# Attention over heads: POOL takes two of eight widths and seven of sixteen heads and adds them in pairs, PE sums the rest

## The diff under test

DVE and POOL split the products of q and k by width instead of by head (DVE 6 of 8 widths, POOL 2), and the products with v by the summed head g (9 and 7) instead of by h. After each of its multiplies POOL adds halves of its own blocks in place: its two widths become one, and six of its seven heads become three. PE then sums 7 width blocks and 13 head blocks of a tile, where it summed 8 and 16. The waits on POOL's product become waits on its add. ACT writes POOL's share of the probabilities for g in 9..15.

```diff
--- before.py
+++ after.py
@@ -2121,7 +2121,8 @@
         oT_all = arena[:, 0:N]
         SCALE = float(1.0 / np.sqrt(np.float32(HD)))
 
-        HQ, HV = 11, 9
+        DQ, GV = 6, 9
+        FOLD = (H - GV) // 2
         PAIRS = TILES // 2
 
         def attention():
@@ -2144,15 +2145,15 @@
             v_of = lambda n: qkv[:, n % 4, 2 * D:3 * D].rearrange("p (g d) -> p g d", d=HD)
             by_head = lambda t: t.rearrange("p (r g) -> p r g", g=H)
 
-            def multiply_qk(eng, n, k, h0, h1):
-                return eng.tensor_tensor(qk[:, n % 2].rearrange("p (d h g) -> p d h g", d=HD, h=H)[:, :, h0:h1],
-                                         q_of(n)[:, :, h0:h1].unsqueeze(3).broadcast_to([P, HD, h1 - h0, H]),
-                                         wide(k).unsqueeze(2).broadcast_to([P, HD, h1 - h0, H]), ALU.mult)
-
-            def multiply_pv(eng, n, p, h0, h1):
-                return eng.tensor_tensor(pv[:, n % 2, :, h0:h1],
-                                         p[:, h0:h1].rearrange("p h g -> p g h").unsqueeze(3).broadcast_to([P, H, h1 - h0, HD]),
-                                         v_of(n).unsqueeze(2).broadcast_to([P, H, h1 - h0, HD]), ALU.mult)
+            def multiply_qk(eng, n, k, d0, d1):
+                return eng.tensor_tensor(qk[:, n % 2].rearrange("p (d h g) -> p d h g", d=HD, h=H)[:, d0:d1],
+                                         q_of(n)[:, d0:d1].unsqueeze(3).broadcast_to([P, d1 - d0, H, H]),
+                                         wide(k)[:, d0:d1].unsqueeze(2).broadcast_to([P, d1 - d0, H, H]), ALU.mult)
+
+            def multiply_pv(eng, n, p, g0, g1):
+                return eng.tensor_tensor(pv[:, n % 2, g0:g1],
+                                         p[:, :, g0:g1].rearrange("p h g -> p g h").unsqueeze(3).broadcast_to([P, g1 - g0, H, HD]),
+                                         v_of(n)[:, g0:g1].unsqueeze(2).broadcast_to([P, g1 - g0, H, HD]), ALU.mult)
 
             def pe_prog(pe):
                 def project(n):
@@ -2165,14 +2166,13 @@
                 def sum_width(n):
                     pair, j = divmod(n, 2)
                     pe.wait_ge(s("product"), n + 1)
-                    if HQ < H:
-                        pe.wait_ge(s("product_pool"), n + 1)
+                    pe.wait_ge(s("folded_qk"), n + 1)
                     if j == 0 and pair >= 1:
                         pe.wait_ge(s("scoresT"), pair)
                     for i in range(2):
-                        for d in range(HD):
+                        for d in range(DQ + 1):
                             last = pe.matmul(ST[:, (2 * j + i) * P:(2 * j + i + 1) * P], qk[:, n % 2, (2 * d + i) * P:(2 * d + i + 1) * P], ident,
-                                             is_transpose=True, start=(d == 0), stop=(d == HD - 1))
+                                             is_transpose=True, start=(d == 0), stop=(d == DQ))
                     last.then_inc(s("width_summed"), 1)
 
                 def turn_scores(pair):
@@ -2186,13 +2186,13 @@
                 def sum_heads(n):
                     b, t = divmod(n, TPB)
                     pe.wait_ge(s("weighted"), n + 1)
-                    if HV < H:
-                        pe.wait_ge(s("weighted_pool"), n + 1)
+                    pe.wait_ge(s("folded_pv"), n + 1)
                     if t == 0 and b >= 2:
                         pe.wait_ge(s("sums"), b - 1)
-                    for g in range(H):
+                    blocks = [*range(GV + FOLD), *range(GV + 2 * FOLD, H)]
+                    for g in blocks:
                         last = pe.matmul(OT[b % 2][:, t * P:(t + 1) * P], pv[:, n % 2, g].rearrange("p h d -> p (h d)"), ident,
-                                         is_transpose=True, start=(g == 0), stop=(g == H - 1))
+                                         is_transpose=True, start=(g == 0), stop=(g == blocks[-1]))
                     last.then_inc(s("heads_summed"), 1)
 
                 def turn_rden(pair):
@@ -2226,8 +2226,7 @@
                     act.wait_ge(s("projected"), n + 1)
                     if n >= 4:
                         act.wait_ge(s("weighted"), n - 3)
-                        if HV < H:
-                            act.wait_ge(s("weighted_pool"), n - 3)
+                        act.wait_ge(s("weighted_pool"), n - 3)
                     act.activation(qkv[:, n % 4, :], QKV[n % 2][:, 0:3 * D], ACT.Copy).then_inc(s("copied"), 1)
 
                 def copy_scores(pair):
@@ -2242,10 +2241,10 @@
                         act.wait_ge(s("weighted"), 2 * pair)
                         act.wait_ge(s("rden"), pair)
                     act.activation(PR[:], shifted[:, pair % 2, :], ACT.Exp, scale=SCALE).then_inc(s("exp"), 1)
-                    if HV < H:
-                        if pair >= 2:
-                            act.wait_ge(s("weighted_pool"), 2 * pair - 2)
-                        act.activation(probs[:, pair % 2, :, HV:H], shifted[:, pair % 2].rearrange("p (t h g) -> p t h g", t=2, h=H)[:, :, HV:H], ACT.Exp, scale=SCALE).then_inc(s("exp_pool"), 1)
+                    if pair >= 2:
+                        act.wait_ge(s("weighted_pool"), 2 * pair - 2)
+                    act.activation(probs[:, pair % 2, :, :, GV:H].rearrange("p t h g -> p (t h) g"),
+                                   shifted[:, pair % 2].rearrange("p (t h g) -> p (t h) g", t=2, h=H)[:, :, GV:H], ACT.Exp, scale=SCALE).then_inc(s("exp_pool"), 1)
 
                 def widen(pair):
                     act.wait_ge(s("rden"), pair + 1)
@@ -2281,7 +2280,7 @@
                     dve.wait_ge(s("projected"), n + 1)
                     if n >= 2:
                         dve.wait_ge(s("width_summed"), n - 1)
-                    multiply_qk(dve, n, QKV[n % 2][:, D:2 * D], 0, HQ).then_inc(s("product"), 1)
+                    multiply_qk(dve, n, QKV[n % 2][:, D:2 * D], 0, DQ).then_inc(s("product"), 1)
 
                 def denominator(pair):
                     dve.wait_ge(s("exp"), pair + 1)
@@ -2295,7 +2294,7 @@
                     if n >= 2:
                         dve.wait_ge(s("heads_summed"), n - 1)
                     p = PR[:, n % 2 * H * H:(n % 2 + 1) * H * H].rearrange("p (h g) -> p h g", h=H)
-                    multiply_pv(dve, n, p, 0, HV).then_inc(s("weighted"), 1)
+                    multiply_pv(dve, n, p, 0, GV).then_inc(s("weighted"), 1)
 
                 def shift(pair):
                     dve.wait_ge(s("scores"), pair + 1)
@@ -2303,8 +2302,7 @@
                     dve.wait_ge(s("top"), pair + 1)
                     if pair >= 2:
                         dve.wait_ge(s("exp"), pair - 1)
-                        if HV < H:
-                            dve.wait_ge(s("exp_pool"), pair - 1)
+                        dve.wait_ge(s("exp_pool"), pair - 1)
                     dve.tensor_tensor(by_head(shifted[:, pair % 2, :]), by_head(SC[:]), top.unsqueeze(2).broadcast_to([P, 2 * H, H]), ALU.subtract).then_inc(s("shifted"), 1)
 
                 def normalise(b):
@@ -2330,19 +2328,25 @@
                     pool.wait_ge(s("copied"), n + 1)
                     if n >= 2:
                         pool.wait_ge(s("width_summed"), n - 1)
-                    multiply_qk(pool, n, qkv[:, n % 4, D:2 * D], HQ, H).then_inc(s("product_pool"), 1)
+                    multiply_qk(pool, n, qkv[:, n % 4, D:2 * D], DQ, HD).then_inc(s("product_pool"), 1)
+                    pool.wait_ge(s("product_pool"), n + 1)
+                    widths = qk[:, n % 2].rearrange("p (d c) -> p d c", d=HD)
+                    pool.tensor_tensor(widths[:, DQ], widths[:, DQ], widths[:, DQ + 1], ALU.add).then_inc(s("folded_qk"), 1)
 
                 def weigh(n):
                     pool.wait_ge(s("exp_pool"), n // 2 + 1)
                     if n >= 2:
                         pool.wait_ge(s("heads_summed"), n - 1)
-                    multiply_pv(pool, n, probs[:, n // 2 % 2, n % 2], HV, H).then_inc(s("weighted_pool"), 1)
+                    multiply_pv(pool, n, probs[:, n // 2 % 2, n % 2], GV, H).then_inc(s("weighted_pool"), 1)
+                    pool.wait_ge(s("weighted_pool"), n + 1)
+                    blocks = pv[:, n % 2].rearrange("p g h d -> p g (h d)")
+                    pool.tensor_tensor(blocks[:, GV:GV + FOLD], blocks[:, GV:GV + FOLD], blocks[:, GV + FOLD:GV + 2 * FOLD], ALU.add).then_inc(s("folded_pv"), 1)
 
                 for i in range(PAIRS + 1):
-                    if i < PAIRS and HQ < H:
+                    if i < PAIRS:
                         product(2 * i)
                         product(2 * i + 1)
-                    if i >= 1 and HV < H:
+                    if i >= 1:
                         weigh(2 * i - 2)
                         weigh(2 * i - 1)
             stage(pe_prog, act_prog, dve_prog, pool_prog)
```

## The program it belongs to

```python
q = (h @ Wq + bq).reshape(b, t, H, HD)                      # H = 16, HD = 8
kv = ((h @ Wdown + bdown) @ Wup + bup).reshape(b, t, H, 2 * HD)
k, v = jnp.split(kv, 2, axis=-1)
att = jnp.einsum('bthd,btgd->bthg', q, k) / np.sqrt(HD).astype(np.float32)
att = jax.nn.softmax(att, axis=-1)
out = jnp.einsum('bthg,btgd->bthd', att, v).reshape(b, t, D)
```

## The kernel as it stood

| quantity | us |
|---|---|
| time, median of 3 runs | 1213.76 (1206.94 to 1218.29) |
| profiled execution, its own time | 1207.02 |
| its span | 1205.0 |
| PE busy | 953.5 |
| DVE busy | 744.6 |
| ACT busy | 443.5 |
| POOL busy | 441.9 |

### Its profile

The page is one execution under the profiler, slowest core; times in us unless marked ns, Lnnn a source line. Parts: engine busy times, 40 slices in busy tenths (PEclk is TensorE's granted clock), DMA queues, the critical chain, the costliest instruction groups (busy, mean ns, idle before and its releaser), DMA issues.

```text
span 1205.0 us, 18977 instructions
## 1 busy us (share of the span) xinstructions
PE 953.5 (79%) x5496; PEld 695.3 (58%) x5498; DVE 744.6 (62%) x1934; ACT 443.5 (37%) x857; POOL 441.9 (37%) x483
## 2 busy tenths in 40 slices
PE   7847688599799378777694698999486999998886
PEld 5623333599689146545361455888263888884343
DVE  1884433455355568787435235776466788886887
ACT  4412222466456165565441233333022223223232
POOL 2177777200540477740001701221632666650000
PEclk9858899799899587898787798999587999998999
DMA  9975561477687111110150800111100000000000
GB/s 295 283 215 156 181 200 53 124 221 211 189 241 208 44 51 53 51 31 1 36 174 11 257 13 23 55 54 46 44 27 1 1 1 1 2 1 9 18 18 26
DMA packets 166652, 109.16 MB, mean 91 GB/s; under 512 B 13153, under 2 KB 154817, under 8 KB 166578
## 3 DMA queue, kind: packets, MB, share of 16 engines
q1 hardware_dynamic: 155042, 85.64, 24.8%
q0 software_dynamic: 10592, 21.48, 5.9%
q10 hardware_dynamic: 944, 1.14, 0.3%
HBM read 56.71 MB, written 51.51 MB: 90 GB/s over the span
## 4 chain that ended last, share of the span: by engine, by line
PE 56%; DVE 24%; issue 6%; DMA 6%; ACT 5%; POOL 1%; SPq 0%; DVEq 0%; ACTq 0%; POOLq 0%
PE psum L1244 8%; PE psum L1255 7%; PE psum L2174 5%; DVE arena L2495 4%; PE psum L2194 4%; PE psum L1234 3%; PE psum L937 3%; PE psum L947 3%; DMA work<-Xs 2%; PE psum L940 2%; DMA arena<-kernel_pad 2%; DVE work L1672 2%; PE psum L2162 2%; PE psum L2402 1%; PE psum L1258 1%
## 5 line engine op out<-in xcount | busy, mean ns | idle before, releaser
L1120 POOL DMA_INDIRECT xtok<-Ys,place x128 | 125.8, 983 | 183.0 <-SPq L1217 88.3
L906 POOL DMA_INDIRECT Xs<-xtok,place x128 | 126.8, 991 | 84.9 <-DVE place L796 46.8
L1180 DVE COPY xn<-arena 128x256 f32 x192 | 45.8, 294 | 80.2 <-issue 79.0
L1284 ACT ACTIVATE work<-psum 128x512 f32<-128x512 f32 (+1 forms) x104 | 49.3, 474 | 87.1 <-PE psum L1255 44.3
L2402 PE MATMUL psum<-work,xn 128*128 128x512 f32 x128 | 65.7, 645 | 17.7 <-DVEq L2499 17.7
L1244 PE MATMUL psum<-work,xn 128*128 128x128 f32 x512 | 71.5, 285 | 1.5 <-ACT xn L1290 1.0
L1234 PE MATMUL psum<-cst,work 128*128 128x128 f32 x296 | 55.4, 298 | 21.7 <-DMA work<-Xs 21.5
L2495 DVE SCALAR_TENSOR_TENSOR arena<-psum,arena 128x128 f32<-128x128 f32 x256 | 69.0, 343 | 4.4 <-DVE arena L2495 4.1
L2148 POOL TENSOR_TENSOR arena<-arena 128x640 f32<-128x640 f32 x32 | 40.5, 1284 | 79.2 <-ACT arena L2231 79.2
L1255 PE MATMUL psum<-xn,work 128*128 128x128 f32 x512 | 67.6, 275 | 0.0
L1244 PEld LDWEIGHTS psum<-work,xn 128*128 128x128 f32 x512 | 65.0, 199 | 3.2 <-ACT work L1278 1.8
(11 more groups left out here) (414 smaller groups left out, 2217.7 us busy)
## 6 DMA issues: line engine op xcount, KB each, us to landing
Xs<-arena SPq DMA_DIRECT2D x32, 512.0 KB, 6.8
work<-Xs SPq DMA_DIRECT2D x64, 256.0 KB, 3.0
Ys<-work SPq DMA_DIRECT2D x64, 256.0 KB, 2.3
arena<-kernel_pad SPq DMA_DIRECT2D x8, 1024.0 KB, 6.9
Xs<-xtok,place POOLq DMA_INDIRECT x160, 2.3
Xs<-arena SPq DMA_DIRECT2D x10, 256.0 KB, 4.5
work<-Xs SPq DMA_DIRECT2D x40, 64.0 KB, 1.8
Ys<-work SPq DMA_DIRECT2D x40, 64.0 KB, 1.5
```

The lines of the kernel that those rows point to most:

```text
L906: pool.indirect_dma_start(out=Xs0[h], out_offset=bass.IndirectOffsetOnAxis(ap=place0[k][:, t:t + 1], axis=0), in_=xtok[:, t, :], in_offset ...
L1120: pool.indirect_dma_start(out=got0[:, t % RING0, k, :], out_offset=None, in_=Ys0[t // TH], in_offset=bass.IndirectOffsetOnAxis(ap=place0[k ...
L1284: act.activation(rows_out[:, r % 4, 0:G, :], PS[4 + r % 2][:, 0:W].rearrange("p (s d) -> p s d", s=G), ACT.Copy).then_inc(s("rows_out"), 1)
```

## Timing with the edit

Change in run time: -0.64%.

The changed kernel took 1202.72 us (median of 8 runs, 1200.0 to 1210.75) against 1211.62 us for the kernel before (8 runs, 1206.61 to 1218.29). The medians lie 8.9 us apart. The ratio that compares the runs is 0.9936, with a 95% interval of 0.9911 to 0.9961: 7.8 us less, between 4.7 and 10.8. The profiled execution took 1200.0 us, its span is 1197.9 us.

What follows compares the result with a forecast made beforehand. TensorE bounds the attention at 9.93 us per pair, then POOL at about 9.2: 11 us saved over 15 periods, 1.7 given back at the end, about 0.5 more from the first pairs, near -10 us: 1204 us, range 1198 to 1213.

Steps and rivals of the forecast that it cites:

- That PE bounded it, and what a matmul is worth: Attention over heads: PE sets 9.93 us per pair; ten matmuls fewer at 0.109 each take 1.09 us, leaving PE at 8.84.
- That DVE stays just under PE: Attention pairs: DVE's product grows about 0.15 us each, so DVE goes from about 8.15 to 8.45 us per pair.
- That POOL becomes the limit, at 9.2 us: Attention pairs: POOL's work, 8.8 us plus waits, about 9.2, sets the pair's time instead of 9.93 us.
- The adds: POOL's adds of 256 and 384 elements in each tile: estimated at 0.6 and 0.85 us.
- The waits of an add on its own multiply: POOL, four such waits per pair: they bring its 8.8 us to about 9.2 us.
- The saving over the stage: Attention over heads: pairs of about 9.2 instead of 9.93 us save 11 us over 15 periods.
- gave back 1.7 us at the end: End of the attention: nothing covers POOL, so the last two adds over heads lie on the chain and cost 1.7 us.
- the first pairs: Start of the attention: the first pairs give about 0.5 us more saving.
- a change of less than 1% was the likeliest case: Whole kernel: chance 0.56 of within 1%, against 0.37 faster by over 1% and 0.07 slower by over 1%.
- The way to the other side: POOL's small adds cost 1.2 us each: pair 10.7 us, kernel about 1227 us; slower by over 1% had chance 0.07.

## Review

### Why the prediction was right, and which term was mis-sized

**The main cause.** The attention over heads was bound by TensorE (PE in the profile), 9.93 us per pair of tiles with 64 summing matmuls in it, and the change takes ten of them off. The pair fell to 9.49 us and not to PE's own 8.84, because GpSimd (POOL), now with two multiplies and two adds for each tile, has no idle time left: 2 x (1.06 + 0.73 + 1.89 + 1.00) = 9.36 us of instructions and 0.13 us between them. With both adds left out and TensorE's work the same, the period fell to 9.08 us and the kernel from 1202.72 to 1194.52 us (in another batch; against the kernel before of each batch, 8.9 and 14.6 us less). The period is the number that shows GpSimd's adds as the limit.

**That PE bounded it, and what a matmul is worth.** The prediction had a pair at 9.93 us on PE's chain and each of the ten matmuls at 0.109 us, so 8.84 us for PE. Right: without the adds every other period is 8.83 us. In both figures TensorE waits 0.45 us for ScalarE (ACT) to widen the denominators, which the prediction did not name and the change does not touch. And with the new split but no matmul taken away, the kernel took 1210.72 us, ratio 1.0014 (0.9981 to 1.0047), with periods of 9.93 us.

**That DVE stays just under PE.** It gave 0.15 us more for each product and 8.45 us per pair. A product went from 1611 to 1745 ns. Between 960 and 1040 us DVE is busy 72.25 us in the changed kernel, which over a period of 9.49 us is 72.25/80 x 9.49 = 8.57 us a pair. It is under PE's in the mean only. In every second pair it also has a normalisation of 0.69 us. Without the adds DVE's last product then comes so late that ACT hands TensorE the widened denominators 0.49 us later, and the pair takes 9.32 us: this way through DVE and ACT is the next limit as soon as GpSimd is out of the way.

**That POOL becomes the limit, at 9.2 us.** The mechanism was right, the size was off: this is the step that was mis-sized. The adds were put at 0.60 and 0.85 us and took 0.73 and 1.00; over the four adds of a pair that is 2 x 0.28 = 0.56 us. The waits of an add on its own multiply were put at 0.4 us for four and took 0.08 each, 0.32; and each multiply starts some 0.05 us before the add ahead of it ends, which gives back 0.19, so that 0.13 us are left. Together a period of 9.49 us instead of 9.2. The two sizes of add lie (997 - 728)/128 = 2.10 ns apart for an element, so some 190 ns of each does not go with the size. The prediction took 2.0 to 2.1 ns an element and named a copy of 4 elements, 210 ns in the kernel before, for the fixed part, but its 0.60 and 0.85 us leave only about 0.07 us for it. With the whole 210 ns its own figures give 0.73 and 1.00 us, which is what the adds took. The Trainium skill, GPSIMD Engine Reference, section 3.1, gives about 2.6 cycles for each element of a two-input operation at 1.2 GHz, which is 2.17 ns as an estimate, and lists a dispatch for each instruction as a term of its own. By that slope the trace agrees, with its 2.10 ns; a part that does not go with the size shows in the adds alone, with some 190 ns, and not in the multiplies, of which that of 512 elements took 1058 ns.

**The saving over the stage.** A period runs from one pair's first sum over widths to the next pair's. The prediction had 11 us over 15 periods; the 14 periods from the second pair on took 132.86 instead of 140.70 us, 7.8 less. That is more than 14 x 0.44 = 6.2, since the first four ran before GpSimd had fallen behind, at 10.56, 8.83, 9.32 and 9.18 us. It gave back 1.7 us at the end, where nothing covers GpSimd's last two adds over heads. Measured are 2.0: 16.65 us from the last sum over widths to the end, against 14.65 before, 14.50 with the adds over widths alone and 16.60 with the adds over heads alone. This is that end in the timeline of the changed kernel:

```profile
1073.59 2.56 DVE L2154 TENSOR_TENSOR arena<-psum,arena 128x1152 f32<-128x1152 f32 x2
...
1074.91 0.99 POOL L2343 TENSOR_TENSOR arena<-arena 128x384 f32<-128x384 f32 x1
1075.86 1.88 POOL L2154 TENSOR_TENSOR arena<-arena 128x896 f32<-128x896 f32 x1
...
1076.05 4.87 PE L2194 MATMUL psum<-cst,arena 128*128 128x128 f32 x26 [1.44 <-POOL arena L2343]
1077.82 0.99 POOL L2343 TENSOR_TENSOR arena<-arena 128x384 f32<-128x384 f32 x1
...
1081.58 0.69 DVE L2311 TENSOR_TENSOR arena<-work,psum 128x512 f32<-128x512 f32 x1 [5.44 <-ACT work L2260]
```

and this is it in the kernel with the adds over heads alone:

```profile
1069.81 1.61 PE L2194 MATMUL psum<-cst,arena 128*128 128x128 f32 x13 [1.43 <-POOL arena L2340]
...
1072.72 1.61 PE L2194 MATMUL psum<-cst,arena 128*128 128x128 f32 x13 [1.30 <-POOL arena L2340]
```

TensorE waits 1.44 us for the add that ends at 1075.90, and its sum of the last tile can't begin before the one that ends at 1078.81. The granted clock from 1070 to 1082 us is 0.86 there, and the last 13 matmuls take 1.97 us on the chain. With the adds over heads alone the clock stayed at 1.00 to the end of the attention, although TensorE waited 1.43 and 1.30 us; the last 13 took 1.62 us, and the end was 16.60 us long all the same. So the waits for the adds make the longer end at the full clock too; of the changed kernel's 2.0 us the low clock can account for 0.35 (1.97 less 1.62) at most.

For the first pairs the prediction had 0.5 us, and there the traces show about 0.1. The width matmuls taken away bring 0.3 to 0.45: with the clock low for the first 8.3 us in both, the new split alone took 15.19 us to the second pair's sum and the adds over widths alone 14.87; the whole change, low for 8.1 us, took 14.74. But the split itself costs 0.27 there: with the clock low for the first 3.4 us in both, the kernel with the adds over heads alone took 13.27 us and the kernel before 13.00, as DVE's longer products lie on the way to the first sums (TensorE's waits for them add up to 4.0 us there and to 3.7 before).

**The sum and the time.** These parts make 7.8 - 2.0 + 0.1 = 5.9 us from the traces, against 10 in the prediction; the measured times say 7.8, between 4.7 and 10.8, so the traces' sum lies inside. The forecast of 1204 us lies 1.3 us from the measured 1202.72, closer than its terms deserve, and that is luck: the saving was forecast 2.2 us too large, and it was taken off a kernel before that measured 1213.76 us in three runs and 1211.62 in eight, 2.1 us too high, so the two cancelled. That a change of less than 1% was the likeliest case was right.

**The way to the other side,** small adds of 1.2 us each, a pair of 10.7 us and a kernel slower than before, did not come: even the larger add takes 1.00 us.

### What to carry to other kernels

Moving work off a limiting engine is worth only the distance to the next engine's full round. Add up that engine's instructions for one round, the small new ones above all, from measured rows and with a fixed part for each. Here ten matmuls fewer were worth 1.09 us of a pair on TensorE, and 0.44 us of it in the kernel. The last round has no other work to hide behind, so what the helper adds there is paid: 2.0 us here. Adding over widths alone avoided that (a last part of 14.50 us instead of 16.65), adding over heads alone gave shorter periods (9.30 us instead of 9.49) with fewer matmuls removed, and each kernel's median ended within 3 us of the whole change.

### What the runs showed of the hardware

GpSimd's adds carry a fixed part that its multiplies do not show. Multiplies of 512, 640 and 896 elements took 1058, 1284 and 1894 ns, nearly in proportion to their size (2.0 to 2.1 ns an element), and the adds of 256 and 384 took 2.8 and 2.6 ns an element. The adds differ from the multiplies in three things (in place, smaller, waiting for the instruction just before), and which of them it is was not tried.

GpSimd and VectorE (DVE) did not slow each other with these operands (VectorE's multiplies read one input from PSUM and one from SBUF, GpSimd's both from SBUF). VectorE's product took 1745 ns while GpSimd was busy 77.33 us of 80, and 1746 ns in the kernel without adds, where GpSimd was busy 51.27:

```profile
960.00:1040.00 80.00, 71.45 (x570) 63.67 (x569) 72.25 (x74) 24.77 (x52) 77.33 (x68) 1.00 0.00 1
```

```profile
960.00:1040.00 80.00, 74.39 (x588) 66.14 (x589) 74.82 (x75) 26.39 (x57) 51.27 (x35) 1.00 0.00 1
```

(The first row is of the changed kernel, the second of the one without adds, both from 960 to 1040 us; busy time of PE, PEld, DVE, ACT and POOL.) For the other direction these two rows are no test, since VectorE is over 90% busy in both. The end of the attention in the changed kernel is one: from 1076.15 to 1081.58 us VectorE does nothing; GpSimd's multiply of 896 elements, from 1075.86 us on, takes 1.88 us, and its add of 384 elements after it 0.99, against 1890 and 997 ns in the mean of all.

In both rows the granted clock was 1.00, which is the 2.4 GHz level, even though TensorE waited in every pair of the changed kernel. From 917 to 922 us, as the attention begins, it was 0.50, the 1.2 GHz level. Waits of nearly the same length at the end of the attention were followed by a fall in one execution (changed kernel, 1.44 us, 0.86 from 1070 to 1082 us) and by none in another (adds over heads alone, 1.43 and 1.30 us, 1.00 throughout).
